# Oscillator and GRU recurrence: stage states summed from three terms in PSUM, linear parts kept by GpSimd, gate inputs in all eight steps

### Which function is being tuned?

```python
def _L0_cond_ref(q0, p0, input_drive_seq, coupling, bias):     # B = 4, T = 512, N = 512
    def _derivative(q, p, drive, coupling, bias):
        i_couple = jnp.tanh(q) @ coupling.T
        dq = q - q ** 3 / 3.0 - p + drive + i_couple + bias
        dp = EPSILON * (q + ALPHA - BETA * p)
        return (dq, dp)

    def _rk4_step(q, p, drive, coupling, bias):
        dq1, dp1 = _derivative(q, p, drive, coupling, bias)
        dq2, dp2 = _derivative(q + 0.5 * DT * dq1, p + 0.5 * DT * dp1, drive, coupling, bias)
        dq3, dp3 = _derivative(q + 0.5 * DT * dq2, p + 0.5 * DT * dp2, drive, coupling, bias)
        dq4, dp4 = _derivative(q + DT * dq3, p + DT * dp3, drive, coupling, bias)
        q_next = q + DT / 6.0 * (dq1 + 2 * dq2 + 2 * dq3 + dq4)
        p_next = p + DT / 6.0 * (dp1 + 2 * dp2 + 2 * dp3 + dp4)
        q_next = jnp.clip(q_next, -CLAMP, CLAMP)
        p_next = jnp.clip(p_next, -CLAMP, CLAMP)
        return (q_next, p_next)
...
def _L1_cond_ref(initial_state, inputs, W_ih, W_hh, b_ih, b_hh):
    def cell(h, x):
        gi = x @ W_ih + b_ih
        gh = h @ W_hh + b_hh
        i_r, i_z, i_n = jnp.split(gi, 3, axis=-1)
        h_r, h_z, h_n = jnp.split(gh, 3, axis=-1)
        r = jax.nn.sigmoid(i_r + h_r)
        z = jax.nn.sigmoid(i_z + h_z)
        n = jnp.tanh(i_n + r * h_n)
        h_new = (1.0 - z) * n + z * h
        return (h_new, h_new)
...
x = x + _L0_cond_ref(cond_2048, cond_2048, x, L0_cond_coupling, L0_cond_bias)
x = x + _L1_cond_ref(cond_2048, x, L1_cond_W_ih, L1_cond_W_hh, L1_cond_b_ih, L1_cond_b_hh)
x = x + _L2_cond_ref(x, ...)   # attention, 16 heads of 32
x = x + _L3_cond_ref(x, ...)   # attention, 16 heads of 128, and an MLP
```

### Which lines change?

- The states are held scaled. Each stage writes the part without the product (PRE) into the PSUM bank between the two banks of the product, and the new state is one tensor_reduce per half over three terms (low part, high part, PRE). It replaces two dependent operations per half. There is one set of banks in place of two.
- The linear combinations of states, p and drive are rows of a tile LIN (5 rows of 16 columns). GpSimd accumulates them after each state is known, with a wide multiply by constant coefficients and a wide add. VectorE no longer computes p in each stage, and ScalarE no longer scales the drive.
- In stage 3, tanh reads the state ahead of its clip (RAW); the clip follows. VectorE does the third part of the GRU's gates, which waits for the sigmoid, ahead of the two reductions.
- The GRU's 96 matmuls are dealt out as 32, 36 and 28, and the gates' input is 18 matmuls in each of the eight steps, not 36 in four.

```diff
-GIN = 4
...
+SUM = [WSCALE / h for h in STEP]
+def combine(*terms):
+    return tuple(sum(c * v[i] for c, v in terms) for i in range(5))
+def linear_parts():
+    unit = [tuple(float(i == j) for j in range(5)) for i in range(5)]
+    p1, q = unit[0], unit[1:]
+    b = EPS_P * STEP[0]
+    p2 = combine((1 - b * BETA, p1), (b, q[0]))
+    p3 = combine((1, p1), (b, q[1]), (-b * BETA, p2))
+    p4 = combine((1, p1), (2 * b, q[2]), (-2 * b * BETA, p3))
+    d = EPS_P * STEP[3]
+    rest = [combine((-WSCALE, p1)),
+            combine((SUM[1], q[0]), (-WSCALE, p2)),
+            combine((SUM[2], q[0]), (-WSCALE, p3)),
+            combine((-SUM[3] / 3, q[0]), (SUM[3] / 3, q[1]), (2 * SUM[3] / 3, q[2]), (-WSCALE, p4)),
+            combine((WSCALE, p1), *((WSCALE * d * m, q[i]) for i, m in enumerate((1, 2, 2, 1))),
+                    *((-WSCALE * d * BETA * m, v) for v, m in ((p1, 1), (p2, 2), (p3, 2), (p4, 1))))]
+    held = (WSCALE, SUM[3], SUM[0], SUM[1], SUM[2])
+    return [[r[i] / held[i] for r in rest] for i in range(5)]
...
-    PL = [[ps(f"osc{i}{h}", [P, 512]) for h in "ab"] for i in range(2)]
+    OSC = ps("osc", [P, 3 * 512])
...
+    HC = HB * B
+    OUT = [OSC[:, 0:512].rearrange("p (t x) -> p t x", t=2), OSC[:, 1024:1536].rearrange("p (t x) -> p t x", t=2)]
+    PRE = OSC[:, 512:1024].rearrange("p (h x) -> p h x", h=2)[:, :, 0:HC]
+    TERMS = [OSC[:, 768 * h:768 * (h + 1)].rearrange("p (t x) -> p x t", t=3)[:, 0:HC, :] for h in range(2)]
+    gru_list = [(m, k, w) for w in (1, 0) for m in range(G3) for k in range(K)]
+    gi_list = [(m, w, x, k) for m in range(G3) for w, x in ((0, 0), (0, 1), (1, 0)) for k in range(K)]
+    GRU_AFTER = (32, 36, 28, 0)
+    GI_STEP = len(gi_list) // CH
+    def pe_low(z, s):
+        c, prev = sets[z], sets[1 - z]
+        def mm(m, k, start):
+            h, col = m // HB, m % HB * B
+            nc.tensor.matmul(OUT[h][:, 0, col:col + B], C[1][:, k, m * P:(m + 1) * P], TX[s % 2][:, k, 0:B],
+                             start=start, stop=False, skip_group_check=True)
+        nc.tensor.wait_ge(c["hi_ready"], 2 * s + 1)
+        for h in range(2):
+            if h == 1:
+                nc.tensor.wait_ge(*((c["q_ready"], 2 * s) if s else (prev["q_ready"], 8)))
+            for k in range(*half[0]):
+                for m in range(*half[h]):
+                    mm(m, k, k == 0 and m == half[h][0])
+        nc.tensor.wait_ge(c["hi_ready"], 2 * s + 2)
+        for k in range(*half[1]):
+            for m in range(K):
+                mm(m, k, False)
...
+    def pe_high(z, s):
         c = sets[z]
...
         nc.tensor.wait_ge(c["lo_ready"], s + 1)
-        for a, b in half:
-            for m in range(a, b):
+        for h in range(2):
+            for m in range(*half[h]):
                 for k in range(K):
-                    r = mm(m, k, C[0], 2 * B, last=(k == K - 1 and m == b - 1))
+                    col = m % HB * B
+                    r = nc.tensor.matmul(OUT[h][:, :, col:col + B], C[0][:, k, m * P:(m + 1) * P],
+                                         TX[s % 2][:, k, :].rearrange("p (t b) -> p t b", t=2), start=False,
+                                         stop=(m == half[h][1] - 1 and k == K - 1), skip_group_check=True)
             r.then_inc(c["mm_done"], 1)
...
...
+        for m, w, x, k in gi_list[i * GI_STEP:(i + 1) * GI_STEP]:
+            r = nc.tensor.matmul(PI[m // 4][:, (m % 4) * CH * B:(m % 4 + 1) * CH * B],
+                                 WI[w][:, k, m * P:(m + 1) * P], XH[x][:, k, ds((chunk - 1) * CH * B, CH * B)],
+                                 start=(w == x == k == 0), stop=(w == 1 and k == K - 1))
+        if i == CH - 1:
             r.then_inc(gi_mm, 1)
     def pe_step(z, chunk, j, osc, gru, gates_in):
         if osc:
+            done = 0
             for s in range(4):
-                pe_osc(z, s)
-                if s < 3 and gru:
-                    pe_gru(z, 32 * s, 32 * s + 32)
+                pe_low(z, s)
+                pe_high(z, s)
+                if gru and GRU_AFTER[s]:
+                    pe_gru(z, done, done + GRU_AFTER[s])
+                    done += GRU_AFTER[s]
         else:
-            pe_gru(z, 0, 96)
+            pe_gru(z, 0, len(gru_list))
...
+                q = Q[s][z] if s else RAW
+                held = SUM[s - 1]
                 for i, (a, b) in enumerate(half):
                     if s == 0:
                         nc.scalar.wait_ge(prev["q_ready"], 7 + i)
                     else:
                         nc.scalar.wait_ge(c["q_ready"], 2 * s - 1 + i)
                     nc.scalar.activation(TX[s % 2][:, a:b, 0:B], kcols(q, a, b).rearrange("p (k b) -> p k b", b=B),
-                                         ACT.Tanh).then_inc(c["hi_ready"], 1)
+                                         ACT.Tanh, scale=1 / held).then_inc(c["hi_ready"], 1)
                     if gru and s == 0 and i == 0:
                         gru_candidate(z)
-                nc.scalar.activation(T32[:, :], q[:, 0:S], ACT.Tanh).then_inc(c["t32_ready"], 1)
-                nc.scalar.activation(SQ[:, :], q[:, 0:S], ACT.Square,
-                                     scale=(STEP[s] / 3.0) ** 0.5).then_inc(c["sq_ready"], 1)
+                nc.scalar.activation(T32[:, :], q[:, :], ACT.Tanh, scale=1 / held).then_inc(c["t32_ready"], 1)
                 if s == 0:
...
+                    nc.scalar.wait_ge(prev["clipped"], 1)
+                nc.scalar.activation(SQ[:, :], Q[s][z][:, :], ACT.Square,
+                                     scale=(WSCALE / 3 / held ** 3) ** 0.5).then_inc(c["sq_ready"], 1)
+                if s == 0:
+                    nc.scalar.mul(QOUT[:, :], Q[0][z][:, :], 1 / held).then_inc(c["out_ready"], 1)
...
+    def pool_add_part(z, n, q, first):
+        wide = lambda x: x.unsqueeze(1).to_broadcast([P, 5 - first, S])
+        nc.gpsimd.tensor_tensor(PART[:, first:5, :], wide(q[:, :]), COEF[n][:, first:5, :], ALU.mult
+                                ).then_inc(sets[z]["lin"], 1)
+        nc.gpsimd.wait_ge(sets[z]["lin"], 2 * n - 1)
+        nc.gpsimd.tensor_tensor(LIN[z][:, first:5, :], LIN[z][:, first:5, :], PART[:, first:5, :], ALU.add
+                                ).then_inc(sets[z]["lin"], 1)
+    def pool_start_linear(z, done):
+        c = sets[z]
+        nc.gpsimd.tensor_tensor(LIN[1 - z][:, :, :], PS[:, :].unsqueeze(1).to_broadcast([P, 5, S]), COEF[0][:, :, :],
+                                ALU.mult).then_inc(c["lin"], 1)
+        nc.gpsimd.wait_ge(c["lin"], done + 1)
+        nc.gpsimd.wait_ge(c["drive_ready"], 1)
+        nc.gpsimd.tensor_tensor(LIN[1 - z][:, 0:4, :], LIN[1 - z][:, 0:4, :],
+                                DRIVE[1 - z][:, :].unsqueeze(1).to_broadcast([P, 4, S]), ALU.add
+                                ).then_inc(c["lin"], 1)
     def pool_step(z, t, osc, gru):
         c, prev = sets[z], sets[1 - z]
-        st = [SQP[s][z] for s in range(4)]
-        add = lambda o, a, b, op=ALU.add: nc.gpsimd.tensor_tensor(o, a, b, op)
         if osc:
...
+            nc.gpsimd.wait_ge(prev["lin"], 8)
+            nc.gpsimd.wait_ge(prev["clipped"], 1)
+            pool_add_part(z, 1, Q[0][z], 1)
         if gru:
             nc.gpsimd.wait_ge(c["h_ready"], 1)
-            add(at(t - LAG - 1), at(t - LAG - 1), H[z][:, :]).then_inc(c["x2_done"], 1)
+            nc.gpsimd.tensor_tensor(at(t - LAG - 1), at(t - LAG - 1), H[z][:, :], ALU.add).then_inc(c["x2_done"], 1)
         if osc:
+            if not (isinstance(t, int) and t == 0):
+                pool_x1(z, t, QOUT)
+            nc.gpsimd.wait_ge(c["q_ready"], 2)
+            nc.gpsimd.wait_ge(c["lin"], 2)
+            pool_add_part(z, 2, Q[1][z], 2)
+            nc.gpsimd.wait_ge(c["q_ready"], 4)
+            nc.gpsimd.wait_ge(c["lin"], 4)
+            pool_add_part(z, 3, Q[2][z], 3)
+            nc.gpsimd.wait_ge(c["p_new"], 1)
+            nc.gpsimd.tensor_scalar(PS[:, :], PNEW[:, :], WSCALE * (CLAMP - ALPHA / BETA),
+                                    WSCALE * (-CLAMP - ALPHA / BETA), ALU.min, ALU.max).then_inc(c["p_ready"], 1)
             nc.gpsimd.wait_ge(c["p_ready"], 1)
...
+            pool_start_linear(z, 6)
...
+        halves = lambda x: x[:, :].rearrange("p (h x) -> p h x", h=2)
+        def tanh_low(s):
+            nc.vector.wait_ge(c["t32_ready"], s + 1)
+            nc.vector.tensor_tensor(TX[s % 2][:, :, B:2 * B], T32[:, :].rearrange("p (k b) -> p k b", b=B),
+                                    TX[s % 2][:, :, 0:B], ALU.subtract).then_inc(c["lo_ready"], 1)
+        def cube(s):
+            rate = ((SUM[0] + WSCALE) / SUM[3], WSCALE / SUM[0], WSCALE / SUM[1], (SUM[3] / 3 + WSCALE) / SUM[2])[s]
+            nc.vector.wait_ge(c["sq_ready"], s + 1)
+            stt(CUBE[:, :], SQ[:, :], rate, Q[s][z][:, :], ALU.subtract, ALU.mult).then_inc(c["cube_done"], 1)
+        def without_product(s):
+            nc.vector.wait_ge(c["cube_done"], s + 1)
+            if s == 0:
+                nc.vector.wait_ge(prev["lin"], 8)
```

(140 more changed lines are left out.)

88 lines of the change are left out of this document (9 added, 79 removed).

### Where does the old version spend its time?

How to read it: one execution, slowest core, us unless ns; L and a number is a source line. 1 busy time by engine, 2 the same in 40 slices (tenths; PEclk the granted TensorE clock), 3 DMA queues, 4 the chain that set the end, 5 groups by cost and what they waited for, 6 DMA issues and landing times. The chain is left out here.

```text
span 6814.7 us, 334114 instructions
## 1 busy us (share of the span) xinstructions
PE 5756.0 (84%) x135392; PEld 4526.4 (66%) x135392; DVE 4841.4 (71%) x28956; ACT 2955.3 (43%) x14239; POOL 1930.4 (28%) x6505
## 2 busy tenths in 40 slices
PE   4888888888888888888888888577777799999599
PEld 3888888888888888888888888322223455555244
DVE  6877888787877878788888787355553677777733
ACT  2444444444444444444444444243431455555311
POOL 2333333333333333333333333100001333333300
PEclk9999999999999999999999999888887899999799
DMA  2000000000000000000000000000000344444200
GB/s 107 5 5 5 5 5 5 5 5 5 5 5 5 5 5 5 5 5 5 5 5 5 5 5 5 12 11 17 19 19 38 72 85 84 77 85 72 73 6 18
DMA packets 330111, 156.06 MB, mean 23 GB/s; under 512 B 281280, under 2 KB 318144, under 8 KB 327360
## 3 DMA queue, kind: packets, MB, share of 16 engines
q1 hardware_dynamic: 328512, 133.42, 8.7%
HBM read 49.47 MB, written 4.19 MB: 8 GB/s over the span
## 5 line engine op out<-in xcount | busy, mean ns | idle before, releaser
L220 ACT ACTIVATE tanh_parts<-state 128x8 f16<-128x8 f32 x4096 | 850.3, 209 | 1628.8 <-DVE state L435 1357.5
L130 PE MATMUL osc0a<-tanh_parts,coupling_lo 128*128 128x4 f16 x8192 | 554.8, 168 | 461.8 <-ACT tanh_parts L220 252.6
L156 PE MATMUL gates<-h_parts,w_hh_lo 128*128 128x8 f16 x24576 | 814.9, 168 | 50.7 <-DVE h_parts L314 36.9
L156 PE MATMUL gates<-h_parts,w_hh_hi 128*128 128x8 f16 x24576 | 811.3, 168 | 20.9 <-issue 14.8
L156 PEld LDWEIGHTS gates<-h_parts,w_hh_lo 128*128 128x128 f16 x24576 | 737.2, 104 | 90.6 <-DVE h_parts L314 38.3
L130 PEld LDWEIGHTS osc0a<-tanh_parts,coupling_lo 128*128 128x128 f16 x8192 | 471.8, 105 | 486.6 <-issue 276.2
L156 PEld LDWEIGHTS gates<-h_parts,w_hh_hi 128*128 128x128 f16 x24576 | 739.9, 104 | 28.1 <-issue 28.0
L130 PE MATMUL osc1a<-tanh_parts,coupling_lo 128*128 128x4 f16 x8192 | 560.1, 167 | 57.6 <-issue 27.3
L130 PE MATMUL osc1b<-tanh_parts,coupling_lo 128*128 128x4 f16 x8192 | 551.5, 166 | 30.0 <-issue 29.5
L130 PE MATMUL osc0b<-tanh_parts,coupling_lo 128*128 128x4 f16 x8192 | 548.9, 166 | 0.0
L362 DVE SCALAR_TENSOR_TENSOR p_rate<-state 128x16 f32<-128x16 f32 x2048 | 358.2, 175 | 248.4 <-issue 180.2
(11 more groups left out here) (270 smaller groups left out, 15535.5 us busy)
## 6 DMA issues: line engine op xcount, KB each, us to landing
l_w_head<-in_qkv_w SPq DMA_DIRECT2D x48, 256.0 KB, 3.4
l_stage<-in_w SPq DMA_DIRECT2D x8, 1024.0 KB, 5.2
l_q_stack<-l_more_prob SPq DMA_DIRECT2D x192, 32.0 KB, 1.9
l_k_stack<-l_more_prob SPq DMA_DIRECT2D x192, 32.0 KB, 1.8
l_ada_w<-in_ada_w SPq DMA_DIRECT2D x1, 6144.0 KB, 17.4
x_time_major<-in_x SPq DMA_DIRECT2D x1, 4096.0 KB, 12.5
l_w_head<-in_out_w SPq DMA_DIRECT2D x16, 256.0 KB, 4.6
l_probT<-l_prob_parts SPq DMA_TRANSPOSE x256, 3.1
```

Source lines behind the costliest of these rows:

```text
L130: r = nc.tensor.matmul(PL[s % 2][h][:, col:col + cols], w[:, k, m * P:(m + 1) * P], TX[s % 2][:, k, 0:cols], start=first[h], stop=last, sk ...
L156: r = nc.tensor.matmul(PG[:, m * 8:m * 8 + 8], WH[w][:, k, m * P:(m + 1) * P], HX[:, k, :], start=(n == 0), stop=(n == len(gru_list) - 1), ...
L220: nc.scalar.activation(TX[s % 2][:, a:b, 0:B], kcols(q, a, b).rearrange("p (k b) -> p k b", b=B), ACT.Tanh).then_inc(c["hi_ready"], 1)
```

### How long did it take before?

| | |
|---|---|
| Time, median of 3 runs (lowest to highest) | 6787.22 us (6786.25 to 6787.25) |
| Profiled execution: its own time | 6816.72 us |
| Profiled execution: span | 6814.7 us |
| Granted TensorE clock, mean (share of full speed) | 0.966 |
| Busy share: TensorE matmul | 84% |
| Busy share: VectorE | 71% |
| Busy share: ScalarE | 43% |
| Busy share: GpSimd | 28% |

### What did the forecast say?

The prediction took the recurrence's chain of tanh, product and new state to bind together with TensorE. Its terms, 2.0, 2.5 and 0.9 us, sum to 5.4 us per chunk, times 64 about 345 us: 6440 us, range 6320 to 6620.

### Faster or slower?

Change in run time: -2.9%.

| | before | after |
|---|---|---|
| Time, median (lowest to highest) | 6786.74 us (6780.51 to 6787.25) | 6589.9 us (6586.3 to 6593.01) |
| Profiled execution: span | 6814.7 us | 6590.5 us |
| Granted TensorE clock, mean | 0.966 | 0.964 |

The ratio is 0.9712, with a 95% interval of 0.9695 to 0.9729. The change makes the kernel 197 us faster; the forecast was 347 us. The two spans differ by more, 224 us: the traced execution of the kernel before took 6816.72 us, 30 us above its median.

What follows compares the result with a forecast made beforehand.

Steps and rivals of the forecast that it cites:

- its two other terms: Per chunk of eight steps: 2.0 us from gates' input filling TensorE's gap after stage 3, 0.9 us from stage 3's changes.
- The gates' input fills the idle gaps: After stage 3 in every step, gate-input matmuls fill TensorE's gap; 2.0 of 2.7 us of waiting per chunk would go.
- The new state comes one operation earlier: In each of 32 stages per chunk, one dependent addition fewer saves an estimated 0.08 us, 2.5 us per chunk.
- Stage 3 loses its clip, and the reductions stand behind the gate product: In stage 3, losing the clip saves 0.9 us per chunk; the order keeps most of the gap, filled with gate matmuls.
- The loop's edge stays as it is: At the loop's edge, TensorE's wait of about 3.4 us, once per chunk, was expected to stay.
- GpSimd's wide operations fit: GpSimd's operations of up to 80 columns take 0.4 us each, about 5.5 us per step, within a 7.4 us step.
- The way to a slower kernel that the prediction named: GpSimd's wide operations take twice the estimate and their chain through p sets the step at 8.6 us: about 7070 us.

### Why the kernel became 197 us faster, and not 347 us

The main cause is the shorter way from product to tanh: the new state is one reduction over three terms in PSUM per half, where two dependent additions stood. With the second addition alone put back, the changed kernel took 6872.88 us in place of 6565.69 on the same chip, 307 us more. That is more than the whole gain, because the rest of the change is a loss without it: that kernel took 109 us more than the one before. The operations removed besides the additions matter little: with 13 unread operations per step given back to VectorE, the kernel lost 42 us.

So the time fell within the range partly by luck. The forecast counted 2.5 us per iteration of eight steps for the addition, and it was worth 4.7 us (a mean iteration of 66.26 us with it, 61.58 us without). It counted 2.9 us for its two other terms together, and all of the change but the merged addition costs some 1.9 us per iteration. Two errors of opposite sign left 2.8 us of the 5.4 in the loop, (197 - 24) / 62: the two iterations ahead of the loop gave 24 of the 197 us.

**The gates' input fills the idle gaps (forecast 2.0 us per iteration, 128 us): wrong.** TensorE was idle after stage 3 because the next step's tanh wasn't there, three times 0.91 us per iteration. The prediction took filled idle time for saved time. Work that moves into a gap shortens nothing unless it stood on the path where it came from. The 36 matmuls of a full step had been nearly hidden in the same gap: one interval of 1.81 us had grown to 2.22. The kernel before with the gates' input spread alone took 6759.63 us beside 6755.37 (ratio 1.0004). Its trace has 278 waits for tanh that sum to 119.7 us where there were 138 of 125.8 us. Beside the shorter chain the spread is worth something: with the gates' input put back into four steps the changed kernel took 0.7 to 0.9% more (49 to 58 us), as its gap is too short for 36 matmuls.

**The new state comes one operation earlier (forecast 0.08 us per stage): right, and far too low.** In the two iterations without GRU work the second addition cost 0.32 or 0.33 us in each of the four stages. In a typical step of the loop it cost 0.38, 0.06, 0.00 and 0.33 us, 0.77 in all. The two intervals in the middle are TensorE's: from product to product it has 64 and 68 matmuls there, which at 27 ns each take 1.7 and 1.8 us, and the intervals are 1.69 and 1.81 us. This is also why the loop gained so little of what the chain gained. Without GRU work a step went from 7.35 to 5.87 us; in the loop, where its 242 matmuls alone take some 6.5 us, it went from 7.57 to 7.07.

**Stage 3 loses its clip, and the reductions stand behind the gate product (forecast 0.9 us per iteration): not borne out.** The interval from stage 3 to the next stage 0 did fall from 2.11 to 1.94 us, 1.4 us per iteration, but with the second addition put back it was 2.27 us, longer than before. The merged addition gave that gain, and the rest of the change took 0.16 us of it back; which part of the rest, no run shows. Moving the reductions is no cure. With both ahead of the gate product the first tanh came earlier, but the GRU's candidate came 0.12 us later and the second tanh stood behind it in ScalarE's queue; the typical step took 7.16 us in place of 7.07.

**The loop's edge stays as it is: wrong.** TensorE is idle between its last matmul ahead of the loop's branch and its first one behind it for a mean of 3.43 us in the kernel before, 3.39 us after and 3.41 us with no gates' input in step 7. This kernel's traces agree with what the Trainium skill says in "Runtime: NRT & Kernel Launch", section "Instruction fetch mechanics", that a taken branch to a target outside the fetched pages forces a fetch before execution goes on. Before, TensorE would have waited for tanh anyway during part of that stop. Now 18 matmuls of the gates' input stand between stage 3's product and the branch, and the wait for tanh is shorter, so more of the same stop is exposed. The edge's excess over typical intervals rose from 3.23 to 4.03 us, about 50 us in 62 iterations. With step 7 freed of the gates' input it fell to 3.39 us, and the kernel took 6532.68 us, a ratio of 0.9667 against 0.9712 and 0.9699 for the changed kernel on two other chips.

VectorE had a stop of its own at the edge, 135.6 us in 46 times from 1000 to 4000 us, of which 16.8 us in 48 times are left, and the packets of one instruction queue (q14 on the page) went from 434 to 65. In the changed kernel such a stop isn't on the path: with the 13 unread operations the stop came back (140.3 us in 48 times, 433 packets), and the edge's excess was 4.0 us as without them.

**GpSimd's wide operations fit: right.** The 80-column multiply took 354 ns (estimate 0.4 us), and VectorE waited 0.3 us for its results over the whole run. The way to a slower kernel that the prediction named, a chain through p that sets the step, doesn't show up.

What stays open: besides the stop at the branch, TensorE stops 78 matmuls into an iteration (1.06 us on average) and then again at intervals of about 128 matmuls, 0.3 to 0.4 us each. The first of these grew with the change (the s1 to s2 interval at the edge went from 2.37 to 2.77 us while the typical one fell from 1.82 to 1.69) and didn't go with step 7's matmuls (2.68 us). No run tries to remove them. Open too is which part of the change costs the 109 us that the kernel with two additions loses against the one before.

### What carries over to other kernels?

When a chain and a busy engine bind together, price each alone: what the chain gains counts only down to the engine's own work, here 242 matmuls per step. Idle time of the busiest engine is a symptom of what it waits for: ask what ends the gap before counting filler work as a gain, and price filler at the time by which the steps it leaves are longer. On a chain of small dependent operations, merging two into one is worth more than taking many independent ones off the same engine: 8 second additions per step were worth 307 us, 13 others 42 us. A part of a change that is worth nothing alone, as the spread gates' input was, can be worth something beside another. Keep filler matmuls away from the end of a loop body, where the branch's stop can pass under a wait that is there anyway.

### What did the runs show of the hardware?

- A reduction of 128x24 PSUM values to 128x8 took 182 ns on VectorE (busy 483.6 us for 3072), about as long as an addition of two 128x8 operands (0.16 to 0.17 us). The Trainium skill, "VectorE: DVE Perf Modes", section "Rules for kernel authors", calls tensor_reduce the slowest operation of the engine and suggests to consider restructuring where it is on a hot path. At this size it is some 10% longer than the addition, and here the reduction was the gain.
- Putting the second addition back cost 0.77 us per typical step, in intervals that grew unevenly: 0.38, 0.06, 0.00 and 0.33 us. TensorE's own queue hides the longer way in stages 1 and 2, and it is exposed around the start of a step. Without GRU work it cost 0.32 or 0.33 us in every stage.
- TensorE started its matmuls 27 ns apart (median) in the kernels before and after.
- TensorE stopped for 3.3 to 3.6 us on average at the loop's branch in seven of the kernels, wherever its last matmul stood. In the kernel after it also stopped for 0.3 to 0.4 us at matmuls 206, 329 and 457 of an iteration.
- The kernel before took 6755 to 6787 us on different chips, 0.5% apart.
